# Query and key projections: another scratch layout, five result buffers and one rotation table

## What was changed

The scratch of queries and keys is laid out with the even rows of all heads of a batch first and then the odd ones, 32 rows to an entry. The 128 rows of one store then follow one another with one stride. In attention the loads of queries and keys become four of 32 partitions instead of two of 64. `rot` has five slots, one for each pair. There is one rotation table of three parts (-sin, cos, sin) instead of two tables of four parts; the scale of the scores, 1/8, goes from the query table into the key weights, by one operation of ScalarE. The weights are loaded in four pieces and the table in three, each with a semaphore of its own, and each engine waits for a piece where it first uses it.

```diff
@@ -932,12 +932,11 @@
 GROUP = HEADS // KV
 
 
-def qkv(nc, x2_T, Wqk, Wv, rope_q, rope_k, q_scr, k_scr, v_scr):
+def qkv(nc, x2_T, Wqk, Wv, rope_t, q_scr, k_scr, v_scr):
 
     TC = 512
     CHUNKS = TOKENS // TC
     PAIRS = KV + 1
-    HALF = HD // 2
     PER = TC // P
     xT_view = x2_T.rearrange("(k p) t -> p k t", p=P)
     v_view = v_scr.rearrange("(n p) d -> p n d", p=P)
@@ -956,17 +955,19 @@
 
         w_qk = sb("w_qk", [P, KD, 2 * PAIRS, P])
         w_v = sb("w_v", [P, KD, KV * HD])
-        rope = sb("rope", [P, 2, 4, LENGTH])
+        rope = sb("rope", [P, 3, LENGTH])
         xt = sb("xt3", [P, 2, KD, TC])
         even = sb("even", [P, 2, 2, TC])
         odd = sb("odd", [P, 2, 2, TC])
-        rot = sb("rot", [P, 2, 2, TC])
+        rot = sb("rot", [P, PAIRS, 2, TC])
         v_sb = sb("v_sb", [P, 2, PER, KV * HD])
         ps_qk = pb("ps_qk", [P, 2, 2, TC])
         ps_v = pb("ps_v", [P, PER, KV * HD])
 
-        w_ld = tally("qkv_w_ld")
-        rope_ld = [tally("rope_ld0", 32), tally("rope_ld1", 32, 1)]
+        w_ld = [tally("qkv_w_ld%d" % n, 16) for n in range(4)]
+        scaled = tally("k_scaled")
+        rope_first = [tally("rope_ld0", 16), tally("rope_ld1", 16)]
+        rope_later = tally("rope_later", 16, 1)
         xt_ld = [tally("xt3_ld0"), tally("xt3_ld1")]
         qk_ps = tally("qk_ps", PAIRS)
         v_ps = tally("v_ps")
@@ -974,7 +975,7 @@
         even_done = tally("even_done", PAIRS)
         odd_done = tally("odd_done", PAIRS, 1)
         rot_done = tally("rot_done", PAIRS)
-        qk_out = [tally("qk_out0", 32 * PAIRS, 1), tally("qk_out1", 32 * PAIRS, 1)]
+        qk_out = [tally("qk_out%d" % p, 32, 1) for p in range(PAIRS)]
         v_out = [tally("v_out0", 16, 1), tally("v_out1", 16, 1)]
 
         block = ctx.enter_context(nc.Block())
@@ -982,15 +983,16 @@
         @block.sync
         def _(sp):
             sp.dma_start(xt[:, 0, :, :], xT_view[:, :, 0:TC]).then_inc(xt_ld[0].sem, 16)
-            sp.dma_start(w_qk[:, :, :, :], Wqk.rearrange("(k p) b n -> p k b n", p=P)).then_inc(w_ld.sem, 16)
-            sp.dma_start(w_v[:, :, :], Wv.rearrange("(k p) n -> p k n", p=P)).then_inc(w_ld.sem, 16)
-            rope_ld[1].credit(sp)
-            for half in range(2):
-                cols = slice(half * LENGTH // 2, (half + 1) * LENGTH // 2)
-                for kind, src in enumerate((rope_q, rope_k)):
-                    sp.dma_start(rope[:, kind, :, cols], src[:, :, cols]).then_inc(rope_ld[half].sem, 16)
-                if half == 0:
-                    sp.dma_start(xt[:, 1, :, :], xT_view[:, :, TC:2 * TC]).then_inc(xt_ld[1].sem, 16)
+            wqk_view = Wqk.rearrange("(k p) b n -> p k b n", p=P)
+            sp.dma_start(w_qk[:, :, 0:2, :], wqk_view[:, :, 0:2, :]).then_inc(w_ld[0].sem, 16)
+            sp.dma_start(rope[:, :, 0:TC], rope_t[:, :, 0:TC]).then_inc(rope_first[0].sem, 16)
+            sp.dma_start(w_qk[:, :, 2 * KV:, :], wqk_view[:, :, 2 * KV:, :]).then_inc(w_ld[2].sem, 16)
+            sp.dma_start(w_qk[:, :, 2:2 * KV, :], wqk_view[:, :, 2:2 * KV, :]).then_inc(w_ld[1].sem, 16)
+            sp.dma_start(w_v[:, :, :], Wv.rearrange("(k p) n -> p k n", p=P)).then_inc(w_ld[3].sem, 16)
+            sp.dma_start(xt[:, 1, :, :], xT_view[:, :, TC:2 * TC]).then_inc(xt_ld[1].sem, 16)
+            sp.dma_start(rope[:, :, TC:2 * TC], rope_t[:, :, TC:2 * TC]).then_inc(rope_first[1].sem, 16)
+            rope_later.credit(sp)
+            sp.dma_start(rope[:, :, 2 * TC:], rope_t[:, :, 2 * TC:]).then_inc(rope_later.sem, 16)
             for o in qk_out + v_out:
                 o.credit(sp)
             with sp.Fori(0, CHUNKS // 2) as i:
@@ -998,18 +1000,16 @@
                 batch = sp.snap(i // (CHUNKS // 4))
                 pos = [sp.snap(((2 * i + s) % (CHUNKS // 2)) * TC) for s in range(2)]
                 first = [sp.snap((2 * i + s) * PER) for s in range(2)]
-                q_row = [sp.snap(batch * HEADS + GROUP * g) for g in range(KV)]
-                k_row = sp.snap(batch * KV)
+                q_row = [[sp.snap(batch * 2 * HEADS + eo * HEADS + GROUP * g) for g in range(KV)] for eo in range(2)]
+                k_row = [sp.snap(batch * 2 * KV + eo * KV) for eo in range(2)]
                 for s in range(2):
                     c = 2 * i + s
                     for p in range(PAIRS):
-                        slot = (s * PAIRS + p) % 2
                         sp.wait_ge(rot_done.sem, rot_done.at(c, p + 1))
                         for eo in range(2):
-                            rows = slice(eo * HALF, (eo + 1) * HALF)
-                            to = (q_scr[bass.ds(q_row[p], GROUP), rows, bass.ds(pos[s], TC)] if p < KV
-                                  else k_scr[bass.ds(k_row, KV), rows, bass.ds(pos[s], TC)])
-                            sp.dma_start(to, rot[:, slot, eo, :]).then_inc(qk_out[slot].sem, 16)
+                            to = (q_scr[bass.ds(q_row[eo][p], GROUP), :, bass.ds(pos[s], TC)] if p < KV
+                                  else k_scr[bass.ds(k_row[eo], KV), :, bass.ds(pos[s], TC)]).rearrange("h r t -> (h r) t")
+                            sp.dma_start(to, rot[:, p, eo, :]).then_inc(qk_out[p].sem, 16)
                     sp.wait_ge(v_ev.sem, v_ev.at(c))
                     sp.dma_start(v_view[:, bass.ds(first[s], PER), :], v_sb[:, s, :, :]).then_inc(v_out[s].sem, 16)
 
@@ -1017,23 +1017,29 @@
             for s in range(2):
                 sp.wait_ge(xt_ld[s].sem, 16 * (CHUNKS // 2 + 1))
                 sp.wait_ge(v_out[s].sem, v_out[s].at(CHUNKS // 2 - 1))
-                sp.wait_ge(qk_out[s].sem, qk_out[s].at(CHUNKS // 2 - 1))
+            for o in qk_out:
+                sp.wait_ge(o.sem, o.at(CHUNKS - 1))
 
         @block.tensor
         def _(pe):
-            pe.wait_ge(w_ld.sem, 32)
+            pe.wait_ge(w_ld[0].sem, 16)
             with pe.Fori(0, CHUNKS // 2) as i:
                 for s in range(2):
                     c = 2 * i + s
                     pe.wait_ge(xt_ld[s].sem, 16 * (i + 1))
                     for p in range(PAIRS):
                         slot = (s * PAIRS + p) % 2
+                        if p == 1:
+                            pe.wait_ge(w_ld[1].sem, 16)
+                        if p == KV:
+                            pe.wait_ge(scaled.sem, 1)
                         pe.wait_ge(odd_done.sem, odd_done.at(c, p - 1))
                         for eo in range(2):
                             for k in range(KD):
                                 last = nc.tensor.matmul(ps_qk[:, slot, eo, :], w_qk[:, k, 2 * p + eo, :], xt[:, s, k, :],
                                                         start=k == 0, stop=k == KD - 1)
                         last.then_inc(qk_ps.sem, 1)
+                    pe.wait_ge(w_ld[3].sem, 16)
                     pe.wait_ge(v_ev.sem, v_ev.at(c - 1))
                     for n in range(PER):
                         for k in range(KD):
@@ -1044,6 +1050,8 @@
         @block.scalar
         def _(act):
             v_ev.credit(act)
+            act.wait_ge(w_ld[2].sem, 16)
+            nc.scalar.activation(w_qk[:, :, 2 * KV:, :], w_qk[:, :, 2 * KV:, :], ACT.Copy, scale=float(HD ** -0.5)).then_inc(scaled.sem, 1)
             with act.Fori(0, CHUNKS // 2) as i:
                 for s in range(2):
                     c = 2 * i + s
@@ -1054,25 +1062,25 @@
         @block.vector
         def _(dve):
             odd_done.credit(dve)
-            dve.wait_ge(rope_ld[0].sem, 32)
+            dve.wait_ge(rope_first[0].sem, 16)
             with dve.Fori(0, CHUNKS // 2) as i:
                 pos = [dve.snap(((2 * i + s) % (CHUNKS // 2)) * TC) for s in range(2)]
-                dve.wait_ge(rope_ld[1].sem, rope_ld[1].at(i % 2 - 1))
+                dve.wait_ge(rope_later.sem, rope_later.at(i % 2 - 1))
                 for s in range(2):
                     c = 2 * i + s
+                    dve.wait_ge(rope_first[s].sem, 16)
                     for p in range(PAIRS):
                         slot = (s * PAIRS + p) % 2
-                        kind = p // KV
                         dve.wait_ge(qk_ps.sem, qk_ps.at(c, p + 1))
                         for eo, dst, done in ((0, even, even_done), (1, odd, odd_done)):
                             nc.vector.tensor_tensor(dst[:, slot, :, :],
                                                     ps_qk[:, slot, eo:eo + 1, :].to_broadcast((P, 2, TC)),
-                                                    rope[:, kind, 2 * eo:2 * eo + 2, bass.ds(pos[s], TC)],
+                                                    rope[:, 1 - eo:3 - eo, bass.ds(pos[s], TC)],
                                                     ALU.mult).then_inc(done.sem, 1)
                         dve.wait_ge(even_done.sem, even_done.at(c, p + 1))
                         dve.wait_ge(odd_done.sem, odd_done.at(c, p + 1))
-                        dve.wait_ge(qk_out[slot].sem, qk_out[slot].at(i - 1, 32 * ((s * PAIRS + p) // 2) + 32 * PAIRS))
```

(44 more changed lines are left out.)

## What the kernel has to compute

```python
# x: (2, 2048, 256) float32; four layers, each x = layernorm(x + layer(x))
x = _layernorm(x + mamba(x))            # selective scan, d_inner 512, 16 states
x = _layernorm(x + tree_ffn(x))         # 8 trees of depth 7, masked by the path taken
x = _layernorm(x + _L1_attn_ref(x, Wq, Wk, Wv, Wo))
x = _layernorm(x + experts(x))          # top 8 of 64 experts, 192 wide

def _L1_attn_ref(hidden_states, Wq, Wk, Wv, Wo):
    H, HKV, D = (16, 4, 64)
    q = (hidden_states @ Wq).reshape(b, s, H, D).transpose(0, 2, 1, 3)
    k = (hidden_states @ Wk).reshape(b, s, HKV, D).transpose(0, 2, 1, 3)
    v = (hidden_states @ Wv).reshape(b, s, HKV, D).transpose(0, 2, 1, 3)
    q, k = _apply_rope(q, cos, sin), _apply_rope(k, cos, sin)
    scores = einsum('bkgqd,bkpd->bkgqp', q grouped by kv head, k) * D ** -0.5
    probs = softmax(causal(scores))
    out = einsum('bkgqp,bkpd->bkgqd', probs, v)
    return out (heads side by side) @ Wo

def _apply_rope(x, cos, sin):
    xe, xo = x[..., 0::2], x[..., 1::2]
    return interleave(xe * cos - xo * sin, xe * sin + xo * cos)
```

## Baseline

| What | Value |
|---|---|
| median of 3 runs | 5142.48 us (5138.14 to 5155.52) |
| profiled execution, its own time | 5132.4 us |
| span of the profile | 5130.6 us |
| granted TensorE clock, mean | 0.947 |
| VectorE busy over the span | 3699.7 us (72%) |
| TensorE busy over the span | 4350.8 us (85%) |
| VectorE busy from 1760 to 1820 us, within qkv | 36.48 of 60 us |
| DMA in that stretch | 0.37 busy, 125 GB/s |
| each rotation operation (40 even, 40 odd, 40 add) | 1.22 us |
| queue time of one q/k store's issue on SyncE | 0.56 us median |

### Profiler output for the unedited kernel

The page is one execution under the profiler, slowest core; times in us unless marked ns, Lnnn a source line. Parts: engine busy times, 40 slices in busy tenths (PEclk is TensorE's granted clock), DMA queues, the critical chain, the costliest instruction groups (busy, mean ns, idle before and its releaser), DMA issues. The chain is left out here.

```text
span 5130.6 us, 83669 instructions
## 1 busy us (share of the span) xinstructions
PE 4350.8 (85%) x20410; PEld 3061.4 (60%) x20411; DVE 3699.7 (72%) x7521; ACT 2826.4 (55%) x6543; POOL 1743.6 (34%) x1517
## 2 busy tenths in 40 slices
PE   6877887779999776999999999999986649999960
PEld 2333333346666335888888888888866537777740
DVE  6999999966666556888888888888864433333349
ACT  6777777522222005888888888888853324444420
POOL 5777777610000002121211212121127753333321
PEclk8999999999999998999999999999998869999985
DMA  1000000021111433011210201021035435545558
GB/s 42 13 13 13 13 13 9 9 74 37 38 36 36 168 128 89 26 50 30 54 51 26 58 25 51 26 58 51 25 97 175 168 119 160 155 150 159 154 171 276
DMA packets 323976, 389.89 MB, mean 76 GB/s; under 512 B 118721, under 2 KB 257337, under 8 KB 317899
## 3 DMA queue, kind: packets, MB, share of 16 engines
q1 hardware_dynamic: 250827, 270.27, 17.3%
q0 software_dynamic: 26112, 73.44, 4.0%
q10 hardware_dynamic: 46944, 45.16, 3.2%
HBM read 235.51 MB, written 153.24 MB: 76 GB/s over the span
## 5 line engine op out<-in xcount | busy, mean ns | idle before, releaser
L1524 DVE TENSOR_TENSOR probsT<-ps_t,probsT 128x512 fp32r<-128x512 f32 (+3 forms) x1280 | 779.2, 609 | 136.7 <-ACT probsT L1464 115.8
L1299 PE MATMUL ps_s<-kbuf,qbuf 128*128 (+1 forms) x2602 | 766.8, 379 | 73.2 <-POOL qbuf L1409 36.4
L1464 ACT ACTIVATE probsT<-ps_t 128x512 fp32r<-128x512 f32 (+3 forms) x1280 | 685.3, 535 | 257.2 <-PE ps_t L1312 233.6
L1456 ACT ACTIVATE probs<-ps_s,negm 128x512 f32<-128x512 f32 (+3 forms) x1297 | 811.4, 626 | 27.4 <-DVE negm L1517 26.5
L1324 PE MATMUL ps_o<-probsT,vbuf 128*128 128x512 f32 (+3 forms) x2560 | 815.6, 402 | 6.8 <-ACT folding L1470 6.3
L1504 DVE TENSOR_REDUCE pmax<-ps_s 128x1 f32<-128x512 f32 (+3 forms) x1301 | 777.0, 600 | 46.9 <-PE ps_s L1299 22.9
L1312 PE MATMUL ps_t<-idn,probs 128*128 128x128 f32 x4352 | 695.5, 275 | 13.8 <-DVE probsT L1524 13.8
L445 POOL TENSOR_TENSOR dBx<-u,b_all 128x1024 f32<-128x1024 f32 x256 | 615.6, 2407 | 237.6 <-DVE h L531 226.9
L1312 PEld LDWEIGHTS ps_t<-idn,probs 128*128 128x128 f32 x4352 | 517.8, 142 | 134.5 <-DVE probsT L1524 40.9
L1299 PEld LDWEIGHTS ps_s<-kbuf,qbuf 128*128 128x128 f32 x2602 | 444.7, 189 | 192.2 <-issue 78.6
L1407 POOL CAST qbuf<-qstage 128x512 fp32r<-128x512 f32 x132 | 82.8, 627 | 1271.7 <-DMA qstage<-q_scr 774.6
(11 more groups left out here) (248 smaller groups left out, 7239.9 us busy)
## 6 DMA issues: line engine op xcount, KB each, us to landing
xr<-xs ACTq DMA_DIRECT2D x294, 136.0 KB, 2.2
parts<-y SPq DMA_DIRECT2D x36, 1024.0 KB, 5.2
qstage<-q_scr SPq DMA_DIRECT2D x264, 128.0 KB, 2.9
w_gu<-W_guT SPq DMA_DIRECT2D x64, 384.0 KB
q_scr<-rot SPq DMA_DIRECT2D x64, 256.0 KB
attn<-ostage SPq DMA_DIRECT2D x128, 128.0 KB, 2.0
at<-attn SPq DMA_DIRECT2D x32, 512.0 KB
w_d<-W_downT SPq DMA_DIRECT2D x64, 192.0 KB
```

The source lines that it names most:

```text
L1299: last = nc.tensor.matmul(ps_s[:, u % RING, 0:w], qbuf[:, BAND * s + j, :], kbuf[:, bass.ds(kslot, 1), part, c * CW:c * CW + w], start=par ...
L1456: nc.scalar.activation(probs[:, k, at:at + n, :], ps_s[:, u % RING, 0:n * P], ACT.Exp, bias=negm[:, tile, :], accum_out=sums[:, s, j, c:c ...
L1464: nc.scalar.activation(probsT[:, g % SLOTS, 0, lo:], ps_t[:, t % 2, lo:], ACT.Copy).then_inc(high_t.sem, 1)
L1524: nc.vector.tensor_tensor(probsT[:, g % SLOTS, 1, lo:], ps_t[:, t % 2, lo:], probsT[:, g % SLOTS, 0, lo:].bitcast(F32), ALU.subtract).then ...
```

## Measured

Run time went down by 1.6%.

| | before | after |
|---|---|---|
| median | 5140.31 us (4 runs, 5138.11 to 5155.52) | 5063.16 us (4 runs, 5056.72 to 5064.29) |
| ratio | | 0.9841, 95% interval 0.9824 to 0.9859 |
| span of the profile | 5130.6 us | 5054.9 us |
| granted TensorE clock, mean | 0.947 | 0.948 |

The account below looks back on a forecast made before the run. It took VectorE's own pace to bound the projections' loop once store waits went. Terms: loop -82, start -9.5, drain -6, attention's start +2.5, sum -95 from 5142, giving 5047 us, range 5030 to 5070.

Parts of the forecast that it names:

- The direction: Whole kernel: predicted faster with chance 0.96, the same 0.02, slower 0.02.
- VectorE alone would set the pace of the loop: Projections' rotations: without store waits, forty pairs follow at VectorE's 3.64 us each, 146 us in all.
- The loop: Projections, first to last rotation: 149 us against 231, 82 us less, once VectorE no longer waits for stores.
- The start: Projections, before VectorE's first operation: 1.5 MB instead of 6 to load, some 9 us instead of 18.6, 9.5 less.
- The drain: From the last rotation's end to the next stage: 13 us draining slow stores become some 7, 6 us less.
- Attention's start: Before attention's first scores: twice as many loads issued ahead, 2 to 3 us more, 2.5 in the sum.
- The slower side: Attention: eight extra query loads per head on 31 heads' path add 280 us, giving 5327; chance of slower 0.02.
- slack: Projections' stores: five slots of rot as reserve while stores over 128 rows keep up; no time assigned.

## Review

### Why the prediction was right, and where its sum was off

The forecast was 5047 us with a range of 5030 to 5070; the kernel took 5063.16 us, from 5140.31, ratio 0.9841 (0.9824 to 0.9859). The direction and the cause were right; one step, that VectorE alone would set the pace of the loop, was wrong. The gain forecast for the loop was too large by 15 us and that for the stage's start by 3; a cost of 2.5 us expected in attention did not come and offsets part of that. The time lies in the range because its slower end left 23 us of room, not because the pace of TensorE was in it.

**Main cause.** In the kernel before, a store of queries or keys wrote four entries of 32 rows; these stores ran at about 102 GB/s with between two and three tenths of the 16 DMA engines busy, and the stage waited for them: in the loop, 90.6 us of VectorE's time, and in the drain. With the layout changed alone, in the kernel before, the time was 5070.53 us, which is 70 us of the 77, and VectorE's waits for stores fell to 2.9 us. With the change whole but one unused row between the scratch entries, so that a store's rows are 4 times 32 again, it was 5125.48 us, 62 us slower than the change, and the stores ran at 102 GB/s again. The Trainium skill, DMA: Bandwidth & Descriptors, section "Why a DMA increments its semaphore by 16 and not by 1", says that a transfer is given the largest number of engines, up to 16, that divides the outermost sizes of both its access patterns. By that rule 128 partitions against 4 entries give 4 engines, a quarter, and 128 against 128 give all 16. The trace agrees: between two and three tenths busy at 102 GB/s for the slow stores, and 0.96 busy at 373 GB/s for the loads at the stage's start. The profile gives only the mean share over the 16 engines, so the runs show the shape of the store as the cause, and that four engines carry it rests on the page.

**The loop, forecast at 149 us, took 164.1.** The forecast took it that VectorE would bind once the stores were fast, at 3.64 us a pair. That step failed. VectorE's own pace was even a little better than that: in the trace after, pairs within a chunk follow at 3.53 us. But TensorE has more to do in a chunk: five pairs of 3.43 us and the value projection's 3.46 us are 20.6 us, against 5 times 3.53 = 17.6 us for VectorE; eight chunks of 20.6 are 165. TensorE is busy for 161.8 of the 164.1 us, and VectorE waits 20.1 us for it at the seven turns from one chunk to the next. With half of the value projection and half of the key pair left out, some 3.4 us of TensorE a chunk, the loop took 144.1 us, so TensorE is what binds. The forecast weighed VectorE's pace against that of the stores and never added up TensorE's. The trace before held the number: a pair is eight matmul records that start 0.43 us apart, 3.4 us a pair (each of the four matmuls of the program stands there twice). In this row of it such a pair, with TensorE idle on both sides, takes 3.70 us:

```profile
1756.53 3.70 PE L1034 MATMUL ps_qk<-xt,w_qk 128*128 128x512 f32 x8 [1.36 <-DVE odd L1068]
```

The Trainium skill, FP8 and Floating Point Precision, section "TensorE Precision Notes", says that a true FP32 product takes four passes through the array. From that page's four passes, and a column a cycle taken for each, 512 columns at 2.4 GHz would be an estimated 0.85 us for a matmul; the two records of 0.43 us agree.

**The start, forecast 9.5 us shorter, was 6.8 us shorter (18.6 to 11.8).** The term was too large by 2.7 us: the forecast allowed some 9 us for the whole start, the lower clock included. Fewer bytes ahead of the first pair did bring TensorE's start from 8.2 to 4.9 us after the first issue. The first pair then took 6.7 us, with the granted clock at 0.56 in that stretch, near the lower level of 1.2 GHz, after 8.3 us without a matmul; at the full clock a pair takes 3.4 us. VectorE's first operation was released by this pair and no longer by the tables. In the kernel before, this slow pair was hidden behind the longer wait for the tables. The forecast also put the loads at 330 GB/s, where the trace before has 373. In the three other kernels with the new order of the loads the start took 10.2 to 11.2 us, so some of the miss is what executions differ by.

**The drain, forecast 6 us shorter, was 5.7 us shorter (13.2 to 7.5).** Right, and of the layout: with the layout alone it was 7.7 us, and with one unused row between the scratch entries and five slots 30.7 us.

**Attention's start, forecast 2.5 us longer, was the same (14.5 and 14.6).** Twelve loads instead of six stood ahead of the constants, and their issues took 5.4 us in all instead of 3.7, as one issue was shorter. The first scores nonetheless came as long after the first issue as before.

**The slower side,** priced at 280 us for eight extra query loads per head on the path, did not occur: from attention's first scores to the end the kernel before took 3169.5 us and the one after 3171.1. The issues were cheaper than the 1.13 us that the forecast took from one row: 0.53 us median before and 0.36 us after. GpSimd, which takes the queries in, waited for their loads 720.5 us in 1715 us of attention, and 747.5 us in a stretch as long of the kernel before; it works a head ahead, and no wait of TensorE for it is among the longest nine of that stretch.

**What the five slots bring: nothing that the runs show.** With two slots and all else as changed, the kernel took 5062.49 us (5056.50 to 5068.16). The forecast called the slots slack and gave them no term, which was right. The new order of the loads and the single table together bring 8 us, the difference between 5070.53 us (layout alone) and 5062.49 us (two slots, all else); the starts of their traces, 18.3 and 10.2 us, say the same.

### What to carry to other kernels

Look at the busy share of the DMA engines beside the rate while an engine waits for transfers: here a rate that stayed flat with a quarter of the engines busy was a matter of the transfer's shape, and more buffers mostly moved the wait (with five slots and slow stores, VectorE's 90.6 us of waits for stores fell to 18.0, but rotations and drain together fell only from 244.3 to 236.3 us, and the kernel, with the new order of the loads in it as well, was 15 us faster than before instead of 77). Before taking an engine's own pace as what will be left once a wait goes, add up a whole round for every engine, here 20.6 us for TensorE against 17.6 for VectorE, from their records and with all that they do in the round.

### What the runs showed of the hardware that was not expected

- SyncE's store issue depends on the stores' shape, at the same 256 KB: 0.56 us median with the outer dimension of 4 and two slots, 0.33 us with 128 rows and still two slots, 0.34 us with 128 rows and five, and 1.99 us for the queries' stores with the outer dimension of 4 and five slots, when many stores were under way. In that last kernel the late token loads behind the issues cost TensorE 25.8 us.
- Two stores of the slow shape issued one right after the other stayed at 102 GB/s together, and between two and three tenths of the engines stayed busy: the second one brought no further engines into use.
- Loads of 32 partitions issued at once did not slow attention's start, though there were twice as many: the key load's issue took 0.53 us for 64 partitions and 0.37 us for 32.
